# A graph-attention layer on one core: full-height bias and selector matmuls, a second pair of score banks, eight unread matmuls a tile

## The chip, the cores and the metric

The kernel runs on one core of a Trainium2 chip. The metric is the device time of one execution in microseconds, from launch to end. The profile's span is the time from the first to the last instruction of the program and stands a little below it.

## The reference

`x` has 100000 rows of 256 columns; there are 25000 edges, sorted by `dst`. Per row `h = relu(layernorm(x))`; then one graph-attention layer with 8 heads of 32 columns, a residual, a layer norm and a two-layer network:

```python
xp = (h @ W).reshape(n, H, HD)
e = leaky_relu(a_src[src] + a_dst[dst], 0.2)      # edges and one self-loop per row
ex = exp(e - segment_max(e, dst)[dst])
alpha = ex / (segment_sum(ex, dst)[dst] + 1e-16)
out = segment_sum(alpha * xp[src], dst)
r = out + bias + h
hn = layernorm(r) * ln_g + ln_b
x + relu(hn @ W1 + b1) @ W2 + b2
```

## The kernel before, in words

All five engines run a program of their own (`nc.Block()`), in order, and wait for one another on semaphores. `pipeline` calls an engine's `step` once for each tile; inside a step `at(k)` is the tile k places back, so one step does different phases of different tiles. There are three stages after a short set-up, each with 196 tiles.

**First stage (lines 304 to 535).** A tile is 512 rows of `x`, as 128 partitions with 4 rows each (Q = 4). VectorE takes the statistics, GpSimd the inverse root, ScalarE makes `h` (L491). TensorE turns it (L507), ScalarE and VectorE copy it out as a high and a low fp32r part (L484, L378). For each of the 4 quarters TensorE multiplies with W and the attention columns in six matmuls of 272 columns (L517: three products of high and low parts, two halves of the contraction), and adds the bias with a seventh, L519: `ones_rows` against `bias_rows`, which have two partitions, the bias's high and low part. ScalarE copies the four banks out (L475). SyncE stores one buffer `ev` twice, columns 0 to 272 to `xp_rows` and 16 to 288 to `state_rows` (L342, L343), and loads `x` up to eight tiles ahead (L329). Every fourth tile the masks of equal `dst` among neighbouring edges are made and stored.

**Second stage (lines 538 to 861).** A tile is 128 columns of the edge list: edge `c` of each partition's run of 196 edges. GpSimd gathers by indirect DMA the source row (L661), the destination's score (L662) and the destination's state row `old` (L650), and stores `new` back (L638). Edges of one destination that stand in different partitions of a tile are joined by mask matmuls; a store not yet visible is made good by links to the two tiles before (L739, L740, L748, L751, with m32). In every step:

- TensorE: pS, the sums of weights (L734) and of the states linked (L739, L740); six bf16 matmuls of 512 columns into `pK`, which nothing reads (L742, called fillers here); pF, the old row plus linked rows (L746, L748, L751), in one of two banks; the selectors, pG (L764, L765): for two heads, `apart` (minus a large number where the edges don't belong together) plus the scores picked by `pick` out of `sT`, each of which has 16 partitions, two matmuls a bank; in every fourth step the transposes of scores (L772); then pV, the weighted sum of rows (L779).
- VectorE: L794 (state so far, needs `old` and pS), L803, L805, L811 (`new`, from kept and pV of the tile before), L823 to L833 (gains and weight), L837 (weighed), L839 (kept, from pF), L845 (the maximum over the pair of banks pG, 1024 columns), and in every fourth step L852 to L860 (scores of four tiles ahead).
- GpSimd, in this order: store L638 (waits for L811), gather L650, gathers L661 and L662.

The selectors of a group of four tiles are spread over four steps, two heads in each; before each the matmuls wait until L845 has read the pair (L760, L761).

**Third stage (lines 864 to 1090).** Tiles of 512 rows again. GpSimd adds h and the message (L1004) and x and b2 (L1007), ScalarE normalizes (L1025, L1050), TensorE turns (L1065), multiplies with W1 in twelve matmuls of 512 columns (L1087) with a bias matmul from two partitions behind each six (L1089), and with W2 in 24 of 256 (L1075).

Of the kernel before, what the change touches and what calls it, by code (L numbers as in the profile page):

```python
# [55 lines left out]
def gat_kernel(nc, x, src, dst, w, att_src, att_dst, bias, ln_g, ln_b, w1, b1, w2, b2, out):  # L56
# [24 lines left out]
    with ExitStack() as whole:  # L81
# [31 lines left out]
        power_col = sb("power_col", [P, 1], BF16)  # L113
        pick = sb("pick", [A2, H, P], F32R)
        wx = [sb(f"wx{k}", [P, KC, DX], F32R) for k in range(2)]
        w1p = [sb(f"w1p{k}", [P, KC, D], F32R) for k in range(2)]
        w2p = [sb(f"w2p{k}", [P, KC, D], F32R) for k in range(2)]
        b1_rows = sb("b1_rows", [2, D], F32R)
        bias_rows = sb("bias_rows", [2, D], F32R)
        ones_rows = sb("ones_rows", [2, CH], F32R)  # L120
        b2b = sb("b2b", [P, D])
# [12 lines left out]
        with ExitStack() as st:  # L134
# [9 lines left out]
            lbcol = sb("lbcol", [P, KC], F32, st)  # L144
            row_f = sb("row_f", [2, 2, D], F32, st)
            row_high = sb("row_high", [2, 2, D], F32R, st)
            row_low = sb("row_low", [2, 2, D], F32, st)
            row_part = sb("row_part", [2, 2, D], F32, st)
            ones_f = sb("ones_f", [2, CH], F32, st)
            zero = sb("zero", [P, 2, DS], F32, st)  # L150
            pickf = sb("pickf", [A2, H, P], F32, st)
            poweri = sb("poweri", [P, 2], I32, st)
# [14 lines left out]
            @block.sync  # L167
            def _(sp):
                by_row = "(c p) n -> p c n"
                for k, v in enumerate((bias, b1)):  # L170
                    sp.dma_start(row_f[:, k], v.rearrange("(a n) -> a n", a=1).broadcast_to([2, D])).then_inc(loaded, 16)
                sp.dma_start(wf[:], w.rearrange(by_row, p=P)).then_inc(loaded, 16)
                sp.dma_start(w1f[:], w1.rearrange(by_row, p=P)).then_inc(loaded, 16)
                sp.dma_start(w2f[:], w2.rearrange(by_row, p=P)).then_inc(loaded, 16)
                for k, a in enumerate((att_src, att_dst)):
                    sp.dma_start(att[:, k], a.rearrange("(a h) d -> a (h d)", a=1).broadcast_to([P, D])).then_inc(loaded, 16)
                sp.dma_start(b2b[:], b2.rearrange("(a n) -> a n", a=1).broadcast_to([P, D])).then_inc(loaded, 16)
                for col, v in ((gcol, ln_g), (lbcol, ln_b)):
                    for c in range(KC):
                        sp.dma_start(col[:, c:c + 1], v[c * P:(c + 1) * P].rearrange("(p a) -> p a", a=1)).then_inc(loaded, 16)  # L180
                sp.wait_ge(padded, 2)
                for tile, v in ((s_in, src), (d_in, dst)):
                    sp.dma_start(tile[0:FULL, :], v[0:FULL * C].rearrange("(p t) -> p t", t=C)).then_inc(indexed, 16)
                    sp.dma_start(tile[FULL:P, 0:REST], v[FULL * C:E].rearrange("(p t) -> p t", p=1)).then_inc(indexed, 16)
                sp.wait_ge(padded, 3)
                sp.dma_start(state_rows[N:NS, :].rearrange("(p r) n -> p r n", r=2), zero[:]).then_inc(zeroed, 16)
                sp.wait_ge(zeroed, 16)
# [28 lines left out]
            def _(dve):  # L216
# [27 lines left out]
                dve.wait_ge(turned0, 1)  # L244
                nc.vector.tensor_tensor(row_f[:, 1], pb[0:2, 0, 0:D], row_f[:, 1], ALU.add).then_inc(folded, 1)
                dve.wait_ge(folded, 6)
                nc.vector.tensor_copy(row_high[:], row_f[:]).then_inc(folded, 1)
                dve.wait_ge(folded, 7)
                nc.vector.tensor_tensor(row_low[:], row_f[:], row_high[:].bitcast(F32), ALU.subtract)
                nc.vector.tensor_scalar(row_part[:], row_high[:].bitcast(F32), ident[0:2, 0:1], None, ALU.mult).then_inc(folded, 1)  # L250
                dve.wait_ge(folded, 8)
                for k, rows_of in enumerate((bias_rows, b1_rows)):
                    nc.vector.scalar_tensor_tensor(rows_of[:], row_low[:, k], ident[0:2, 1:2], row_part[:, k], ALU.mult, ALU.add)

# [6 lines left out]
            @block.tensor  # L261
            def _(pe):
                pe.wait_ge(loaded, 16 * 12)
                for c in range(KC):
                    ins = nc.tensor.matmul(pb[0:2, 0, 0:D], lbcol[:, c:c + 1].broadcast_to([P, 2]), w1f[:, c],
                                           start=(c == 0), stop=(c == KC - 1))
                ins.then_inc(turned0, 1)
# [270 lines left out]
        with ExitStack() as st:  # L538
# [7 lines left out]
            score_parts = sb("score_parts", [P, 4, A2], F32R, st)  # L546
            sT = sb("sT", [A2, 2, 512], F32R, st)
            apart = sb("apart", [P, 2, 512], BF16, st)
# [16 lines left out]
            pE = ps("pE", [P, 512], st)  # L565
            pG = ps("pG", [P, 2, 4, P], st)
            pS = ps("pS", [P, 512], st)
            pV = ps("pV", [P, 512], st)
            pK = ps("pK", [P, 512], st)
            pF = [ps(f"pF{k}", [P, 512], st) for k in range(2)]  # L570

# [6 lines left out]
            s_turned = sem("s_turned", st)  # L578
            sT_ready = sem("sT_ready", st)
            apart_ready = sem("apart_ready", st)  # L580
            spread_out = sem("spread_out", st)
# [101 lines left out]
            @block.scalar  # L683
            def _(act):
                def step(at):
                    c, u, v, z = at(12), at(5), at(10), at(11)
# [25 lines left out]
                    if u.live and u.slot(4) == 0:  # L712
                        k = u.slot(16) // 4
                        act.wait_ge(s_turned, u.n + 4)
                        if u.after(8):
                            act.wait_ge(spread_out, u.n - 4)
                        nc.scalar.activation(sT[:, k % 2], pE[0:A2], ACT.Copy).then_inc(sT_ready, 4)
                        act.wait_ge(mask_in[k], (u.n - 4 * k) + 16)
                        nc.scalar.activation(apart[:, k % 2], mks[:, k, 0].rearrange("p t n -> p (t n)"), ACT.Copy, bias=-FAR, scale=FAR).then_inc(apart_ready, 4)
# [3 lines left out]
            def _(pe):  # L723
                def step(at):
                    c, u = at(12), at(5)
                    if c.live:
# [8 lines left out]
                        if c.after(1):  # L735
# [4 lines left out]
                            nc.tensor.matmul(pS[:, 0:A2], m32[:, k, 1], new[:, k1, D:DS], start=not c.after(2), stop=True).then_inc(state_linked, 1)  # L740
                        for _ in range(6):
                            nc.tensor.matmul(pK[:].rearrange("p (t n) -> p t n", t=4), identb[:], identb[:].rearrange("p (t n) -> p t n", t=1).broadcast_to([P, 4, P]), start=True, stop=True)  # L742
                        if c.after(2):
                            pe.wait_ge(kept_made, c.n - 1)
                        pe.wait_ge(old_landed[k], 4 * (c.n - k) + 16)
                        ins = nc.tensor.matmul(pF[j][:, 0:D], ident[:], old[:, k, 0:D], start=True, stop=not c.after(1))  # L746
                        if c.after(2):
                            nc.tensor.matmul(pF[j][:, 0:D], m32[:, k, 2], new[:, k2, 0:D], start=False, stop=False)  # L748
                        if c.after(1):
                            pe.wait_ge(new_made, c.n)  # L750
                            ins = nc.tensor.matmul(pF[j][:, 0:D], m32[:, k, 1], new[:, k1, 0:D], start=False, stop=True)  # L751
                        ins.then_inc(row_linked, 1)
                    for i in range(4):
                        q = at(6 + i)
                        if q.live and q.slot(4) == 0:
# [3 lines left out]
                            pe.wait_ge(sT_ready, q.n + 4)  # L759
                            if q.after(4) or i > 0:  # L760
                                pe.wait_ge(largest, q.n + i)  # L761
                            for h in range(2):
                                whole_bank = pG[:, h].rearrange("p t n -> p (t n)")
                                nc.tensor.matmul(whole_bank, identb[:], apart[:, k], start=True, stop=False)  # L764
# [17 lines left out]
            @block.vector  # L782
            def _(dve):
                def step(at):
                    b, c, u, z = at(13), at(12), at(5), at(11)
# [32 lines left out]
                    if c.live:  # L818
# [19 lines left out]
                        dve.wait_ge(row_linked, c.n + 1)  # L838
                        nc.vector.tensor_tensor(per_head(kept[:, j]), per_head(pF[j][:, 0:D]), widened(gain[:, j, 0]), ALU.mult).then_inc(kept_made, 1)  # L839
                    for i in range(4):  # L840
                        q = at(7 + i)
                        if q.live and q.slot(4) == 0:
                            s = q.slot(16)
                            dve.wait_ge(spread_out, q.n + i + 1)
                            nc.vector.tensor_reduce(stt[:, s:s + 4, 2, 2 * i:2 * i + 2].rearrange("p t h -> p h t"), pG[:], AX_X, ALU.max).then_inc(largest, 1)  # L845
                    if u.live and u.slot(4) == 0:
# [267 lines left out]
```

## Time and profile before

| | |
|---|---|
| median of 3 runs | 4542.84 us (4500.58 to 4560.39) |
| profiled execution | 4542.05 us |
| its span | 4540.2 us |
| TensorE matmul busy | 4063.1 us (89%) |
| VectorE, ScalarE, GpSimd busy | 2651.5, 2375.8, 2259.1 us |
| mean granted TensorE clock | 0.915 |

How to read the rows below. PE is TensorE (matmuls), PEld its weight loads, DVE VectorE, ACT ScalarE, POOL GpSimd; L519 is line 519 of the kernel. A row of the timeline has start and length in us, engine, line, operation, out<-in, rows*columns of the weights and the shape of the moving operand, how many instructions were merged, and in brackets the idle time before and who ended it. A matmul's length includes its way through the array, so in a stream the distance from start to start is shorter. An fp32 matmul shows as two. A row of the windows has the stretch, its length, the busy time (and count) of PE, PEld, DVE, ACT and POOL, the granted TensorE clock as a share of full speed, the busy share of the 16 DMA engines, and GB/s. A row of the groups has the count, then busy us and the mean length of one in ns, then the engine's idle time ahead of them.

### The profile page before, as it was taken

What the parts mean: (1) busy time and instruction counts of PE and PEld (TensorE: products, weight loads), DVE (VectorE), ACT (ScalarE), POOL (GpSimd) and SP (SyncE); (2) the same over time, 40 slices, a digit from 0 to 9 for tenths busy, and PEclk for the clock granted to TensorE, in tenths of its full rate; (3) what the DMA queues carried; (4) which work ended last, traced back from release to release, by engine and by line L of the source; (5) the groups of instructions that cost most, each with busy time, mean ns of one, the idle gap of its engine ahead of it and who ended that gap; (6) DMA issues with size and microseconds to landing.
All of it is one profiled execution on the core that took longest, in us unless ns stands there. A gap on an engine that the chain in (4) does not pass through costs nothing. (4 is left out here: it accounts for less than half of the span.)

```text
span 4540.2 us, 84519 instructions
## 1 busy us (share of the span) xinstructions
PE 4063.1 (89%) x21652; PEld 2990.2 (66%) x21748; DVE 2651.5 (58%) x8372; ACT 2375.8 (52%) x5441; POOL 2259.1 (50%) x2471
## 2 busy tenths in 40 slices
PE   7999999999777777777777777759999999999999
PEld 5888888888644444444444444437777777777777
DVE  6666666666434444444444444447777777777776
ACT  5777777777511111111111111148888888888885
POOL 2222222222244444444444444367778777787774
PEclk9999999999967788877778788879999999999999
DMA  6888888888712222221222222145555555565553
GB/s 204 288 289 285 287 287 286 287 288 286 248 50 58 62 59 63 63 58 54 58 59 59 63 63 59 47 155 203 205 205 208 206 205 203 204 208 206 203 205 117
DMA packets 446113, 753.80 MB, mean 166 GB/s; under 512 B 36762, under 2 KB 339228, under 8 KB 445980
## 3 DMA queue, kind: packets, MB, share of 16 engines
q1 hardware_dynamic: 411484, 669.69, 43.7%
q0 software_dynamic: 34496, 82.74, 6.5%
q14 instruction: 99, 0.81, 0.1%
q8 instruction: 34, 0.56, 0.1%
HBM read 384.33 MB, written 367.97 MB: 166 GB/s over the span
## 5 line engine op out<-in xcount | busy, mean ns | idle before, releaser
L517 PE MATMUL p<-wx,hT 128*128 128x272 f32 x4704 | 798.4, 306 | 0.0
L517 PEld LDWEIGHTS p<-wx,hT 128*128 128x128 f32 x4704 | 629.9, 189 | 75.6 <-issue 0.2
L1087 PE MATMUL p<-nT,w1p 128*128 128x512 f32 x2352 | 637.4, 407 | 3.1 <-DVE uT L951 3.1
L1075 PE MATMUL p<-w2p,uT 128*128 128x256 f32 x4704 | 599.4, 284 | 0.9 <-DVE y L981 0.9
L638 POOL DMA_INDIRECT state_rows<-new,taken_r x196 | 197.8, 1009 | 772.6 <-DVE weight L833 453.1
L691 ACT ACTIVATE stt<-pS 128x8 f32<-128x8 f32 x196 | 34.7, 177 | 1044.5 <-DVE stt L794 1036.5
L1075 PEld LDWEIGHTS p<-w2p,uT 128*128 128x128 f32 x4704 | 564.7, 189 | 1.5 <-issue 1.5
L456 POOL TENSOR_TENSOR norm<-ven,half 128x4 f32<-128x4 f32 x196 | 202.5, 1033 | 718.8 <-issue 712.1
L1004 POOL TENSOR_TENSOR r<-hs_,msg 128x1024 f32<-128x1024 f32 x196 | 468.7, 2391 | 118.6 <-issue 75.5
L1087 PEld LDWEIGHTS p<-nT,w1p 128*128 128x128 f32 x2352 | 415.2, 189 | 123.4 <-issue 51.9
L951 DVE SCALAR_TENSOR_TENSOR uT<-p,uT 128x512 fp32r<-128x512 f32 x392 | 270.8, 691 | 355.6 <-ACT uT L1034 355.6
L1007 POOL TENSOR_TENSOR xb<-xs_,b2b 128x1024 f32<-128x1024 f32 x196 | 465.6, 2376 | 0.0
L378 DVE TENSOR_TENSOR hT<-pt,hT 128x512 fp32r<-128x512 f32 x392 | 252.4, 686 | 341.3 <-ACT hT L484 341.3
L794 DVE TENSOR_TENSOR stt<-old,pS 128x16 f32<-128x16 f32 x195 | 33.4, 171 | 675.0 <-PE pS L740 650.6
L742 PE MATMUL pK<-identb 128*128 128x512 bf16 x1176 | 421.2, 514 | 0.0
L1050 ACT ACTIVATE hs_<-xs_,norm_ 128x256 f32<-128x256 f32 x784 | 406.1, 597 | 26.9 <-DMA xs_<-in_x 22.5
L491 ACT ACTIVATE hs<-xs,norm 128x256 f32<-128x256 f32 x784 | 405.7, 595 | 14.6 <-DVE norm L385 14.6
L1025 ACT ACTIVATE rn<-r,nmn,rsn 128x256 f32<-128x256 f32 x784 | 406.1, 594 | 8.9 <-DVE nmn L973 8.7
L475 ACT ACTIVATE ev<-p 128x272 f32<-128x272 f32 x784 | 286.3, 391 | 232.2 <-PE p L519 232.2
L1034 ACT ACTIVATE uT<-p 128x512 fp32r<-128x512 f32 x392 | 234.0, 597 | 302.5 <-PE p L1089 281.7
L764 PE MATMUL pG<-apart,identb 128*128 128x512 bf16 x296 | 125.8, 425 | 252.7 <-DVE stt L845 251.4
L764 PEld LDWEIGHTS pG<-apart,identb 128*128 128x128 bf16 x392 | 37.9, 97 | 464.7 <-DVE stt L845 253.9
(147 smaller groups left out, 7541.9 us busy)
## 6 DMA issues: line engine op xcount, KB each, us to landing
xp_rows<-ev SPq DMA_DIRECT2D x196, 544.0 KB, 3.4
state_rows<-ev SPq DMA_DIRECT2D x196, 544.0 KB, 4.8
xs<-in_x SPq DMA_DIRECT2D x196, 512.0 KB, 5.3
xs_<-in_x SPq DMA_DIRECT2D x196, 512.0 KB, 3.4
msg<-state_rows SPq DMA_DIRECT2D x196, 512.0 KB, 5.1
out<-y SPq DMA_DIRECT2D x196, 512.0 KB, 3.2
mask_rows<-mk SPq DMA_DIRECT2D x49, 384.0 KB, 2.4
mks<-mask_rows SPq DMA_DIRECT2D x49, 384.0 KB, 3.4
```

Source lines behind the costliest of these rows:

```text
L378: nc.vector.tensor_tensor(hT[1][:, j, c], pt[:, c], hT[0][:, j, c].bitcast(F32), ALU.subtract).then_inc(hT_low, 1)
L475: ins = nc.scalar.activation(ev[:, k, q, 0:DX], p1[:, q, 0:DX], ACT.Copy)
L491: ins = nc.scalar.activation(hs[:, j, q], xs[:, k, q], ACT.Relu, bias=norm[:, j, 1, q:q + 1], scale=norm[:, j, 0, q:q + 1])
L517: nc.tensor.matmul(p1[:, q, 0:DX], hT[d][:, j, c, q * P:(q + 1) * P], wx[e][:, c], start=(n == 0 and c == 0), stop=False)
L742: nc.tensor.matmul(pK[:].rearrange("p (t n) -> p t n", t=4), identb[:], identb[:].rearrange("p (t n) -> p t n", t=1).broadcast_to([P, 4, P ...
L951: nc.vector.scalar_tensor_tensor(uT[1][:, j, c], p2[:, c], 0.0, uT[0][:, j, c].bitcast(F32), ALU.max, ALU.subtract).then_inc(uT_low, 1)
L1004: pool.tensor_tensor(r[:, k], hs[:, a.slot(2)], msg[:, k], ALU.add).then_inc(r_made, 1)
L1007: pool.tensor_tensor(xb[:, a.slot(8)], xs[:, k], b2b[:].rearrange("p (a n) -> p a n", a=1).broadcast_to([P, Q, D]), ALU.add).then_inc(xb_m ...
L1025: ins = nc.scalar.activation(rn[:, j, q], r[:, k, q], ACT.Identity, bias=nmn[:, k, q:q + 1], scale=rsn[:, k, q:q + 1])
L1050: ins = nc.scalar.activation(hs[:, j, q], xs[:, k, q], ACT.Relu, bias=norm[:, k, 1, q:q + 1], scale=norm[:, k, 0, q:q + 1])
L1075: ins = nc.tensor.matmul(p3[:, q // 2, (q % 2) * D:(q % 2 + 1) * D], uT[d][:, j, c, q * P:(q + 1) * P], w2p[e][:, c], start=(n == 0 and c ...
L1087: nc.tensor.matmul(p2[:, o_], w1p[e][:, c, o_ * P:(o_ + 1) * P], nT[d][:, j, c], start=(n == 0 and c == 0), stop=False)
```

## The change

- `pick`, `bias_rows`, `b1_rows`, `ones_rows` and `sT`, with the tiles that they are made from, get all 128 partitions; the rows past 2 or 16 hold zeros on one side. So L519, L765 and L1089 become 128-row matmuls. `sT` is cleared once by VectorE at the stage's start, ScalarE waits for that (`sT_cleared`) and writes partitions 0 to 15 as before.
- `pG` is two pairs of banks, used in turn. The selectors of step i wait for the reduction two back, not for the last.
- `pF` is one bank instead of two, and `pK` is gone: the fillers, now eight, write `pF` before `old` does. They wait for `kept_made` of the tile before, one tile later than the old wait, and that wait stands ahead of the fillers.
- `ev` and both stores stay.

The diff, cut to its core:

```diff
-        pick = sb("pick", [A2, H, P], F32R)
+        pick = sb("pick", [P, H, P], F32R)
...
-        b1_rows = sb("b1_rows", [2, D], F32R)
-        bias_rows = sb("bias_rows", [2, D], F32R)
-        ones_rows = sb("ones_rows", [2, CH], F32R)
+        b1_rows = sb("b1_rows", [P, D], F32R)
+        bias_rows = sb("bias_rows", [P, D], F32R)
+        ones_rows = sb("ones_rows", [P, CH], F32R)
...
-                    sp.dma_start(row_f[:, k], v.rearrange("(a n) -> a n", a=1).broadcast_to([2, D])).then_inc(loaded, 16)
+                    sp.dma_start(row_f[:, k], v.rearrange("(a n) -> a n", a=1).broadcast_to([P, D])).then_inc(loaded, 16)
...
-            sT = sb("sT", [A2, 2, 512], F32R, st)
+            sT = sb("sT", [P, 2, 512], F32R, st)
...
-            pG = ps("pG", [P, 2, 4, P], st)
+            pG = [ps(f"pG{k}", [P, 2, 4, P], st) for k in range(2)]
             pS = ps("pS", [P, 512], st)
             pV = ps("pV", [P, 512], st)
-            pK = ps("pK", [P, 512], st)
-            pF = [ps(f"pF{k}", [P, 512], st) for k in range(2)]
+            pF = ps("pF", [P, 512], st)
...
-                        for _ in range(6):
-                            nc.tensor.matmul(pK[:].rearrange("p (t n) -> p t n", t=4), identb[:], ...)
+                        if c.after(1):
+                            pe.wait_ge(kept_made, c.n)
+                        for _ in range(8):
+                            nc.tensor.matmul(pF[:].rearrange("p (t n) -> p t n", t=4), identb[:], ...)
+                        pe.wait_ge(old_landed[k], 4 * (c.n - k) + 16)
+                        ins = nc.tensor.matmul(pF[:, 0:D], ident[:], old[:, k, 0:D], start=True, stop=not c.after(1))
                         if c.after(2):
-                            pe.wait_ge(kept_made, c.n - 1)
-                        pe.wait_ge(old_landed[k], 4 * (c.n - k) + 16)
-                        ins = nc.tensor.matmul(pF[j][:, 0:D], ident[:], old[:, k, 0:D], start=True, stop=not c.after(1))
...
-                            if q.after(4) or i > 0:
-                                pe.wait_ge(largest, q.n + i)
+                            if q.after(4) or i > 1:
+                                pe.wait_ge(largest, q.n + i - 1)
                             for h in range(2):
-                                whole_bank = pG[:, h].rearrange("p t n -> p (t n)")
+                                whole_bank = pG[i % 2][:, h].rearrange("p t n -> p (t n)")
...
+                nc.vector.memset(sT[:].bitcast(F32), 0.0).then_inc(sT_cleared, 1)
```

## Rows read from the trace of the kernel before

**Rows 1.** Windows: one stretch in each of the three stages.

```profile
200.00:1100.00 900.00, 900.00 (x5941) 734.13 (x5940) 599.98 (x2122) 653.43 (x1487) 209.40 (x447) 1.00 0.86 286
1400.00:2900.00 1500.00, 1177.28 (x4236) 714.28 (x4323) 664.32 (x2289) 261.25 (x994) 683.38 (x775) 0.81 0.22 60
3200.00:4200.00 1000.00, 1000.00 (x5995) 794.36 (x5993) 719.41 (x1956) 806.93 (x1565) 799.16 (x652) 1.00 0.59 206
```

**Rows 2.** Groups by line: 200 to 1100, 1400 to 2900, 3200 to 4200 us.

```profile
L519 PE MATMUL p<-bias_rows,ones_rows 2*128 2x256 f32 x595 | 226.3, 380 | 0.0
...
L811 DVE TENSOR_TENSOR new<-kept,pV 128x256 f32<-128x256 f32 x173 | 71.5, 413 | 0.0
...
L1087 PE MATMUL p<-nT,w1p 128*128 128x512 f32 x1572 | 422.5, 404 | 0.0
```

**Rows 3.** Timeline of the first stage, TensorE matmuls, then a weight load.

```profile
703.08 0.38 PE L519 MATMUL p<-bias_rows,ones_rows 2*128 2x256 f32 x1
703.39 1.02 PE L517 MATMUL p<-wx,hT 128*128 128x272 f32 x6
704.34 0.38 PE L519 MATMUL p<-bias_rows,ones_rows 2*128 2x256 f32 x1
...
701.82 0.18 PEld L519 LDWEIGHTS p<-bias_rows,ones_rows 2*128 2x128 f32 x1 [0.15 <-issue]
```

**Rows 4.** Timeline of the third stage, TensorE.

```profile
3503.74 3.05 PE L1075 MATMUL p<-w2p,uT 128*128 128x256 f32 x24
3506.62 1.56 PE L1087 MATMUL p<-nT,w1p 128*128 128x512 f32 x6
3508.12 0.50 PE L1089 MATMUL p<-ones_rows,b_rows 2*128 2x512 f32 x1
...
3510.56 1.09 PE L1065 MATMUL pt_<-ident,rn 128*128 128x128 f32 x8
```

**Rows 5.** Windows of 1 us in the first stage.

```profile
706.00:707.00 1.00, 1.00 (x19) 1.00 (x20) 0.00 (x0) 0.40 (x1) 0.22 (x1) 1.00 1.03 355
```

**Rows 6.** Timeline of a second-stage tile, full clock: TensorE, VectorE, GpSimd.

```profile
1607.66 1.46 PE L742 MATMUL pK<-identb 128*128 128x512 bf16 x6
...
1612.40 0.39 PE L764 MATMUL pG<-apart,identb 128*128 128x512 bf16 x1 [1.99 <-DVE stt L845]
...
1607.92 0.17 DVE L794 TENSOR_TENSOR stt<-old,pS 128x16 f32<-128x16 f32 x1 [2.92 <-PE pS L740]
...
1608.69 0.41 DVE L811 TENSOR_TENSOR new<-kept,pV 128x256 f32<-128x256 f32 x1
...
1611.13 1.22 DVE L845 TENSOR_REDUCE stt<-pG 128x8 f32<-128x1024 f32 x1
...
1610.17 1.00 POOL L638 DMA_INDIRECT state_rows<-new,taken_r  x1 [2.16 <-DVE gain L829]
1611.47 0.97 POOL L650 DMA_INDIRECT old<-state_rows,taken_r  x1 [0.31 <-issue]
```

**Rows 7.** Windows over two second-stage tiles.

```profile
1607.90:1615.20 7.30, 5.31 (x25) 3.23 (x24) 3.57 (x12) 1.21 (x5) 3.96 (x5) 1.00 0.22 61
1807.00:1817.20 10.20, 8.55 (x25) 4.94 (x24) 3.72 (x13) 1.18 (x5) 3.86 (x4) 0.67 0.15 42
```

**Rows 8.** Instructions of the tile old, 1400 to 2900 us.

```profile
DMA to landing us min/median/max: 2.8/2.9/4.0
```

**Rows 9.** Timeline of the second stage's last tiles, TensorE.

```profile
2967.99 0.67 PE L746 MATMUL pF<-old,ident 128*128 128x256 f32 x2 [1.02 <-DMA old<-state_rows,taken_r]
...
2970.28 0.70 PE L779 MATMUL pV<-weighed,m 128*128 128x256 f32 x2 [0.74 <-DVE weighed L837]
...
2973.88 0.67 PE L746 MATMUL pF<-old,ident 128*128 128x256 f32 x2 [1.03 <-DMA old<-state_rows,taken_r]
```

**Rows 10.** Timeline of VectorE in every fourth tile's step.

```profile
1821.68 1.22 DVE L845 TENSOR_REDUCE stt<-pG 128x8 f32<-128x1024 f32 x1
...
1823.70 0.19 DVE L860 TENSOR_TENSOR score_parts<-score,score_parts 128x32 fp32r<-128x32 f32 x1
```

More of the change, by code:

```diff
@@ L144, in gat_kernel @@
             lbcol = sb("lbcol", [P, KC], F32, st)
[L145 to L149, printed above, removed]
+            row_f = sb("row_f", [P, 2, D], F32, st)
+            row_high = sb("row_high", [P, 2, D], F32R, st)
+            row_low = sb("row_low", [P, 2, D], F32, st)
+            row_part = sb("row_part", [P, 2, D], F32, st)
+            ones_f = sb("ones_f", [P, CH], F32, st)
             zero = sb("zero", [P, 2, DS], F32, st)
-            pickf = sb("pickf", [A2, H, P], F32, st)
+            pickf = sb("pickf", [P, H, P], F32, st)
             poweri = sb("poweri", [P, 2], I32, st)
@@ L244, in _ @@
                 dve.wait_ge(turned0, 1)
-                nc.vector.tensor_tensor(row_f[:, 1], pb[0:2, 0, 0:D], row_f[:, 1], ALU.add).then_inc(folded, 1)
+                nc.vector.tensor_tensor(row_f[:, 1], pb[:, 0, 0:D], row_f[:, 1], ALU.add).then_inc(folded, 1)
                 dve.wait_ge(folded, 6)
@@ L249, in _ @@
                 nc.vector.tensor_tensor(row_low[:], row_f[:], row_high[:].bitcast(F32), ALU.subtract)
-                nc.vector.tensor_scalar(row_part[:], row_high[:].bitcast(F32), ident[0:2, 0:1], None, ALU.mult).then_inc(folded, 1)
+                nc.vector.tensor_scalar(row_part[:], row_high[:].bitcast(F32), ident[:, 0:1], None, ALU.mult).then_inc(folded, 1)
                 dve.wait_ge(folded, 8)
                 for k, rows_of in enumerate((bias_rows, b1_rows)):
-                    nc.vector.scalar_tensor_tensor(rows_of[:], row_low[:, k], ident[0:2, 1:2], row_part[:, k], ALU.mult, ALU.add)
+                    nc.vector.scalar_tensor_tensor(rows_of[:], row_low[:, k], ident[:, 1:2], row_part[:, k], ALU.mult, ALU.add)
             @block.scalar
@@ L264, in _ @@
                 for c in range(KC):
-                    ins = nc.tensor.matmul(pb[0:2, 0, 0:D], lbcol[:, c:c + 1].broadcast_to([P, 2]), w1f[:, c],
+                    ins = nc.tensor.matmul(pb[:, 0, 0:D], lbcol[:, c:c + 1].broadcast_to([P, P]), w1f[:, c],
                                            start=(c == 0), stop=(c == KC - 1))
@@ L579, in gat_kernel @@
             sT_ready = sem("sT_ready", st)
+            sT_cleared = sem("sT_cleared", st)
             apart_ready = sem("apart_ready", st)
@@ L684, in _ @@
             def _(act):
+                act.wait_ge(sT_cleared, 1)
                 def step(at):
@@ L716, in step @@
                             act.wait_ge(spread_out, u.n - 4)
-                        nc.scalar.activation(sT[:, k % 2], pE[0:A2], ACT.Copy).then_inc(sT_ready, 4)
+                        nc.scalar.activation(sT[0:A2, k % 2], pE[0:A2], ACT.Copy).then_inc(sT_ready, 4)
                         act.wait_ge(mask_in[k], (u.n - 4 * k) + 16)
@@ L740, in step @@
                             nc.tensor.matmul(pS[:, 0:A2], m32[:, k, 1], new[:, k1, D:DS], start=not c.after(2), stop=True).then_inc(state_linked, 1)
-                        for _ in range(6):
-                            nc.tensor.matmul(pK[:].rearrange("p (t n) -> p t n", t=4), identb[:], identb[:].rearrange("p (t n) -> p t n", t=1).broadcast_to([P, 4, P]), start=True, stop=True)
-                        if c.after(2):
-                            pe.wait_ge(kept_made, c.n - 1)
-                        pe.wait_ge(old_landed[k], 4 * (c.n - k) + 16)
-                        ins = nc.tensor.matmul(pF[j][:, 0:D], ident[:], old[:, k, 0:D], start=True, stop=not c.after(1))
-                        if c.after(2):
-                            nc.tensor.matmul(pF[j][:, 0:D], m32[:, k, 2], new[:, k2, 0:D], start=False, stop=False)
+                        if c.after(1):
+                            pe.wait_ge(kept_made, c.n)
+                        for _ in range(8):
+                            nc.tensor.matmul(pF[:].rearrange("p (t n) -> p t n", t=4), identb[:], identb[:].rearrange("p (t n) -> p t n", t=1).broadcast_to([P, 4, P]), start=True, stop=True)
+                        pe.wait_ge(old_landed[k], 4 * (c.n - k) + 16)
+                        ins = nc.tensor.matmul(pF[:, 0:D], ident[:], old[:, k, 0:D], start=True, stop=not c.after(1))
+                        if c.after(2):
+                            nc.tensor.matmul(pF[:, 0:D], m32[:, k, 2], new[:, k2, 0:D], start=False, stop=False)
                         if c.after(1):
                             pe.wait_ge(new_made, c.n)
-                            ins = nc.tensor.matmul(pF[j][:, 0:D], m32[:, k, 1], new[:, k1, 0:D], start=False, stop=True)
+                            ins = nc.tensor.matmul(pF[:, 0:D], m32[:, k, 1], new[:, k1, 0:D], start=False, stop=True)
                         ins.then_inc(row_linked, 1)
@@ L838, in step @@
                         dve.wait_ge(row_linked, c.n + 1)
-                        nc.vector.tensor_tensor(per_head(kept[:, j]), per_head(pF[j][:, 0:D]), widened(gain[:, j, 0]), ALU.mult).then_inc(kept_made, 1)
+                        nc.vector.tensor_tensor(per_head(kept[:, j]), per_head(pF[:, 0:D]), widened(gain[:, j, 0]), ALU.mult).then_inc(kept_made, 1)
                     for i in range(4):
@@ L844, in step @@
                             dve.wait_ge(spread_out, q.n + i + 1)
-                            nc.vector.tensor_reduce(stt[:, s:s + 4, 2, 2 * i:2 * i + 2].rearrange("p t h -> p h t"), pG[:], AX_X, ALU.max).then_inc(largest, 1)
+                            nc.vector.tensor_reduce(stt[:, s:s + 4, 2, 2 * i:2 * i + 2].rearrange("p t h -> p h t"), pG[i % 2][:], AX_X, ALU.max).then_inc(largest, 1)
                     if u.live and u.slot(4) == 0:
```

## The prediction

> **What bounds the kernel now.** I read the windows by stage first, then the groups of instructions by line, then timelines inside each stage. The windows [rows 1] split the time in three. In the first stage TensorE is busy all 900 us at full clock, with the DMA engines at 0.86. In the third it is busy all 1000 us at full clock; ScalarE and GpSimd stand near 80%, DMA at 0.59. In the second it is busy 1177 of 1500 us, the granted clock averages 0.81 and no other engine passes half. So TensorE bounds the outer stages, and something that goes round in a circle bounds the middle one. Tile times follow from counts [rows 2]: L519 runs four times a tile, 900 x 4 / 595 = 6.05 us; L811 once, 1500 / 173 = 8.67 us; L1087 twelve times, 1000 x 12 / 1572 = 7.63 us. There are 196 tiles in each stage.
>
> **Part 1, full-height bias rows, first stage.** In the timeline [rows 3] a two-row L519 starts at 703.08 and the next L517 at 703.39: 0.31 us for 256 columns. The six L517 behind it take 0.95. The two-row weight load starts only with its own matmul, after an idle 0.15: it isn't loaded under the matmul before it, and neither is the one behind it. What full-height matmuls cost in a row, the third stage shows [rows 4]: 24 L1075 of 256 columns in 3506.62 - 3503.74 = 2.88 us, 0.12 each; by columns 0.1275 for the 272 of L517. A quarter then costs 6 x 0.1275 + 0.12 = 0.885 instead of 1.26; a tile loses 4 x 0.375 = 1.50 us of TensorE time and needs 4.55.
>
> That is not all gained. The transfers take 0.86 x 6.05 = 5.20 us of all DMA engines per tile, and in the windows of a burst [rows 5] the share is 1.03: the engines are really full then, and no faster TensorE shortens that. Bounds for the tile: 5.20 and 6.05 (no gain). I take 5.35, near the floor, since the transfers are issued tiles ahead and bursts do run at full share. Gain 0.70 x 196 = 137 us.
>
> **Part 2, full-height bias rows, third stage.** The timeline [rows 4] has L1087, L1089, L1087, L1089 from 3506.62 to 3510.56: 3.94 us for 14 matmuls of 512 columns. Inside a group of six, one costs (1.56 - 0.40) / 5 = 0.232 us, with 0.40 for the last one's own length [rows 2]. Fourteen make 3.25, so 0.69 us a tile goes, and TensorE needs 6.94. ScalarE and GpSimd have 0.81 x 7.63 = 6.2 and 6.1 us of work a tile [rows 1], so TensorE stays the bound, though closely. Bounds: 6.94, and 7.63. I take the lower, 0.69 x 196 = 135 us.
>
> Here a rule speaks against the change. The row: two rows of weights, 0.18 us, and a matmul that costs 0.31 instead of 0.12 from start to start [rows 3]. The Trainium skill, "TensorE: Matmul & The Clock Gate", section "LDWEIGHTS (loading the stationary operand)", says that only the columns of a weight load matter, not its height, and its table of small matmuls that one with K=32 takes as long as one with K=128. By that rule parts 1 and 2 are worth nothing; by the row they are worth 272 us.
>
> **Part 3, second pair of banks, second stage.** At full clock [rows 6] TensorE stands idle 1.99 us before L764 until the reduction L845 (1.22 us, at 1611.13) has read the one pair pG. With two pairs it waits for the reduction of the step before, which is long done. What is late next? TensorE itself is busy 5.31 us in such a tile of 7.30 [rows 7]. It gains two more fillers, (1.46 - 0.39) / 5 = 0.214 each [rows 6], and loses some 0.5 on two selector matmuls by the step of parts 1 and 2 (bounds 0 and 0.6): 5.2 us. That is not the bound either. The circle through the state rows is: L794 at 1607.92, L811 at 1608.69, the store L638 at 1610.17, the gather L650 at 1611.47 [rows 6], its landing 2.9 later (median; 2.8 to 4.0) [rows 8], and L794 of the next tile about 0.1 behind that. 0.77 + 1.48 + 1.30 + 2.9 + 0.1 = 6.55 us. The last tiles of the stage, which have no selectors and no other gathers, show that circle bare [rows 9]: L746 at 2967.99 and at 2973.88, 5.89 us apart, each after some 1.02 us idle for the landing. So 5.89 and 7.5 (the sum with the longest landing, 4.0) are the bounds.
>
> **Part 4, what the tile costs then.** In every fourth step the transposes L772 need L860, which VectorE issues behind the reduction; it ends 0.99 us after it, at 1823.89 against 1822.90 [rows 10]. Now the wait for the reduction covers this. Afterwards TensorE waits for it alone: the landing + 0.1 + 3.21 (L794 to L845) + 1.22 + 0.99 = 5.5, then the pV pair (0.70) [rows 9] and about as much again of small matmuls, 6.9 instead of 6.55: 0.1 a tile. Landings above the median and some time at half clock after that wait add another 0.1. I take 6.75. Gain (8.67 - 6.75) x 195 = 374 us.
>
> **The clock.** The 8.67 us is a mixture. A tile at granted clock 1.00 takes 7.30 us, one at 0.67 takes 10.20 [rows 7]. Tiles with 6 us of dense matmuls in the other stages never lost it; here the clock falls with the two-microsecond waits. With those gone from three steps of four, with two more fillers and with selectors over all rows, I expect it near 1.0. The last tiles kept it with waits of 1.02 and 0.74 us [rows 9].
>
> **Smaller edits.** One pF instead of two adds a wait for kept_made ahead of the fillers. Behind it on TensorE stand the fillers, the pF matmuls and all the rest of the step, for which VectorE's L839 waits. But L839 ends before the reduction starts at 3.21 after L794, and TensorE comes to that wait after selectors and pV, so nothing; without that cover it would be under 1.22 us, the reduction. The fillers write the same bank, ahead of old: they lie under the landing's wait of 1.02 [rows 9], and two more use 0.43 of it. The set-up with 128 rows, the wider broadcasts and the memset of sT run once: the column counts stay. I take 1 us; were each of a dozen instructions to cost a reduction's 1.22 more [rows 6], 15, and below zero nothing.
>
> **Sum.** The profiled execution took 4542.05 us (span 4540.2), which is the median of the runs within 1 us. 4542 - 137 - 135 - 374 + 1 = 3897. I forecast 3900 us.
>
> **The rivals.**
> - Height has no effect on the load: a two-row matmul also closes its accumulation, and the 0.31 us could belong to that. Parts 1 and 2 then gain nothing. Against it: the 24 L1075 close four accumulations and still take 0.12 each [rows 4]. 3897 + 272 = 4169. The Trainium skill's rule, weighed above, comes to the same.
> - The first stage doesn't get past its DMA rate: tile still 6.05. For it: 286 GB/s is steady there; against: the share is 0.86 and TensorE waits for nothing. 3897 + 137 = 4034.
> - The gather lands later when tiles follow faster, as at the far end of [rows 8]: tile 7.5. 3897 + 0.75 x 195 = 4043.
> - The clock still falls. At half level TensorE needs twice its 5.2 us, 10.4 a tile; in a third of the tiles, (10.4 + 2 x 6.75) / 3 = 7.97: 3897 + 1.22 x 195 = 4135.
> - Slower: the height does nothing for the load or for the clock, and the fillers become the burden. TensorE then needs 5.31 + 0.43 = 5.74 us at full clock, 11.5 at half, and at half clock it is the bound. With share p of tiles there, 11.5 p + 6.75 (1 - p) passes 8.67 at p = 0.41. At p = 0.6 it is 9.6: 4542 + 0.93 x 195 = 4723. For it: 0.81 already means about 0.38 of the time at half level. Against: a TensorE that is dense at half level should get its clock back, as the tiles at 1.00 show.
>
> **How the numbers follow.** Forecast 0.66; DMA rate 0.10; later landing 0.08; clock falls 0.08; height without effect 0.05; slower 0.03. Range 3815 to 4090: down to 5.20 in the first stage (29 us) and 6.5 in the second (50 us), up past the two cases at 4040; that leaves out the last three, 0.16. A measurement of this kernel tells some 2% from no change. All cases but the last are faster by over that; for combinations of them I leave 0.03 within 2%. Faster 0.94, same 0.03, slower 0.03.
>
> **What would show it.** L519 to L517 at 0.12 us from start to start, L1089 to L1087 at 0.23; DMA share 0.95 or more in the first stage; tiles of 5.35, 6.75 and 6.94 us; granted clock above 0.95 in the second stage; the wait of L764 for the reduction gone, and TensorE's waits there for DMA old. A first-stage tile of 6 us with cheap bias matmuls would mean the DMA case; dear bias matmuls the rule; a second stage with tiles of 10 us the clock.

## The result, and the profile after

After takes 3767.85 us (median of 4; 3764.25 to 3771.89), before 4533.83 in the same comparison; the ratio is 0.8314, 95% interval 0.8256 to 0.8372: 17% faster. The forecast was 3900 in a range from 3815 to 4090. The sign and every stage's direction were right, and the time lies 47 us below the range.

The windows of after, one stretch in each stage, in the columns of [rows 1]:

```profile
100.00:950.00 850.00, 817.13 (x6888) 786.30 (x6887) 691.33 (x2451) 719.62 (x1719) 243.69 (x517) 1.00 1.04 352
1200.00:2200.00 1000.00, 880.09 (x3938) 541.65 (x4011) 565.19 (x1963) 224.12 (x852) 590.21 (x669) 0.92 0.28 78
2700.00:3500.00 800.00, 800.00 (x5316) 723.28 (x5314) 637.12 (x1733) 692.22 (x1388) 712.66 (x577) 1.00 0.66 228
```

TensorE is still never idle in the third stage. In the first it now has gaps, and the DMA engines show a share of 1.04 and 352 GB/s. In the second the clock has gone from 0.81 to 0.92 (0.93 over the whole stage).

For exact tile times I take the first and the last start of one line of each stage, which the view of one line gives; after L519, L815 (L811 before) and L1093 (L1089 before):

```profile
L519 PE MATMUL p<-bias_rows,ones_rows x784: 276/280/415, 41.7 to 1001.6; 128*128 128x256 f32 x196
...
L815 DVE TENSOR_TENSOR new<-kept,pV x196: 406/414/422, 1053.1 to 2350.8; 128x256 f32<-128x256 f32 x196
...
L1093 PE MATMUL p<-ones_rows,b_rows x392: 392/392/628, 2397.5 to 3754.1; 128*128 128x512 f32 x196
```

The same view of before gives 40.7 to 1225.3, 1283.7 to 2977.0 and 3023.9 to 4529.0. Divided by 195 tile distances:

| us a tile | before | forecast | after | gain, x 195 | forecast gain |
|---|---|---|---|---|---|
| first stage | 6.07 | 5.35 | 4.92 | 225 | 137 |
| second stage | 8.68 | 6.75 | 6.66 | 396 | 374 |
| third stage | 7.72 | 6.94 | 6.96 | 148 | 135 |

The spans differ by 4540.2 - 3765.1 = 775.1 us; the three rows make 769. Of the 129 us that the forecast gain of 646 lacked, 88 are in the first stage.

**The bias matmuls.** The timeline of TensorE in the first stage and in the third; these rows answer to [rows 3] and [rows 4]:

```profile
501.57 1.01 PE L517 MATMUL p<-wx,hT 128*128 128x272 f32 x6 [0.65 <-ACT ev L475]
502.42 0.28 PE L519 MATMUL p<-bias_rows,ones_rows 128*128 128x256 f32 x1
502.54 0.93 PE L517 MATMUL p<-wx,hT 128*128 128x272 f32 x6
...
3004.57 1.55 PE L1091 MATMUL p<-nT,w1p 128*128 128x512 f32 x6
3005.97 0.39 PE L1093 MATMUL p<-ones_rows,b_rows 128*128 128x512 f32 x1
3006.20 1.55 PE L1091 MATMUL p<-nT,w1p 128*128 128x512 f32 x6
```

In before the L1087 behind the two-row L1089 of [rows 4] stood here:

```profile
3508.54 1.66 PE L1087 MATMUL p<-nT,w1p 128*128 128x512 f32 x6
```

L519 to the next L517 is 0.12 us (502.42 to 502.54), where it was 0.31. L1093 to L1091 is 0.23 (3005.97 to 3006.20), where it was 0.42 (3508.12 to 3508.54). And the wait in front of them is gone too: six L1091 come to their L1093 in 1.40 us (3004.57 to 3005.97) instead of 1.50 (3506.62 to 3508.12), and all seven take 1.63 us, 7 x 0.233.

**What bounds the first stage now.** The first of those rows has idle time before it, 0.65 us for ScalarE's copy L475. The chain of waits of the first stage tells what that copy waits for:

```profile
ACT ev L475 <- DMA state_rows<-ev: 128.9, 170, 1.7
```

The copy can't have its buffer until a store of the tile four before has landed. This points to the DMA engines as the bound; more_stores below tests it.

**The second stage.** One tile of GpSimd and VectorE, then TensorE in every fourth step; compare [rows 6] and [rows 10]:

```profile
1604.53 1.00 POOL L638 DMA_INDIRECT state_rows<-new,taken_r  x1 [2.09 <-DVE weight L837]
1605.84 0.98 POOL L650 DMA_INDIRECT old<-state_rows,taken_r  x1 [0.31 <-issue]
...
1608.71 0.17 DVE L798 TENSOR_TENSOR stt<-old,pS 128x16 f32<-128x16 f32 x1 [1.77 <-DMA old<-state_rows,taken_r]
1609.48 0.41 DVE L815 TENSOR_TENSOR new<-kept,pV 128x256 f32<-128x256 f32 x1
...
2235.51 0.58 PE L767 MATMUL pG<-sT,pick 128*128 128x512 f32 x1
2238.40 0.61 PE L774 MATMUL pE<-ident,score_parts 128*16 128x128 f32 x4 [2.30 <-DVE score_parts L864]
```

The gather L650 starts at 1605.84; L798 (L794 before) starts 2.87 later, and it has waited 1.77 us for just that landing. That is the circle that the prediction named; in the waits of the second stage it stands with 100 of 148 tiles:

```profile
DVE stt L798 <- DMA old<-state_rows,taken_r: 194.2, 100, 3.6
```

In the fourth step the transposes L774 come 2.89 us behind the start of the last selector, having waited for the scores.

### The profile page after: what moved, and what is told of

It reads as the page before. It is cut to its first block and busy times, and to the rows that moved or that the text cites. A ratio compares the mean times of both kernels' runs of the same rounds, so it can differ in the third digit from the quotient of the medians.

```text
span 3765.1 us, 85140 instructions
## 1 busy us (share of the span) xinstructions
PE 3455.1 (92%) x22044; PEld 2843.2 (76%) x22140; DVE 2645.4 (70%) x8373; ACT 2298.1 (61%) x5441; POOL 2268.9 (60%) x2471
## 5 line engine op out<-in xcount | busy, mean ns | idle before, releaser
L517 PE MATMUL p<-wx,hT 128*128 128x272 f32 x4704 | 713.1, 292 | 24.1 <-ACT ev L475 24.1
L517 PEld LDWEIGHTS p<-wx,hT 128*128 128x128 f32 x4704 | 634.6, 189 | 34.7 <-ACT ev L475 33.9
L1091 PE MATMUL p<-nT,w1p 128*128 128x512 f32 x2352 | 612.2, 396 | 6.2 <-DVE uT L955 6.2
L1091 PEld LDWEIGHTS p<-nT,w1p 128*128 128x128 f32 x2352 | 430.2, 189 | 93.1 <-issue 6.4
L746 PE MATMUL pF<-identb 128*128 128x512 bf16 x1568 | 425.4, 420 | 0.0
L450 POOL TENSOR_SCALAR ven<-mvn 128x4 f32<-128x4 f32 x196 | 44.7, 228 | 534.2 <-DVE mvn L370 534.2
L361 DVE BATCH_NORM_STATS2 sta<-xs 128x6 f32<-128x256 f32 x784 | 275.5, 414 | 115.5 <-DMA xs<-in_x 112.5
L475 ACT ACTIVATE ev<-p 128x272 f32<-128x272 f32 x784 | 250.0, 403 | 140.4 <-DMA state_rows<-ev 135.9
L985 DVE TENSOR_TENSOR y<-p,xb 128x512 f32<-128x512 f32 x392 | 269.3, 688 | 48.7 <-PE p L1079 48.7
L746 PEld LDWEIGHTS pF<-identb 128*128 128x128 bf16 x1568 | 169.1, 117 | 171.4 <-issue 56.3
```

The costliest lines, as they stand in the source:

```text
L361: ins = nc.vector.bn_stats(sta[:, j, q], xs[:, k, q])
L517: nc.tensor.matmul(p1[:, q, 0:DX], hT[d][:, j, c, q * P:(q + 1) * P], wx[e][:, c], start=(n == 0 and c == 0), stop=False)
L746: nc.tensor.matmul(pF[:].rearrange("p (t n) -> p t n", t=4), identb[:], identb[:].rearrange("p (t n) -> p t n", t=1).broadcast_to([P, 4, P ...
L985: nc.vector.tensor_tensor(y[:, j, 2 * c:2 * c + 2], p3[:, c].rearrange("p (q n) -> p q n", q=2), xb[:, k, 2 * c:2 * c + 2], ALU.add).then_ ...
L1091: nc.tensor.matmul(p2[:, o_], w1p[e][:, c, o_ * P:(o_ + 1) * P], nT[d][:, j, c], start=(n == 0 and c == 0), stop=False)
```

## The experiments

"Tile" is the first-to-last distance above over 195; the clock is the granted one of the second stage, over the same distance.

**One part at a time.** Three kernels, each the change or before with one part:

```diff
# bias_height: before, and only
-        b1_rows = sb("b1_rows", [2, D], F32R)
-        bias_rows = sb("bias_rows", [2, D], F32R)
-        ones_rows = sb("ones_rows", [2, CH], F32R)
+        b1_rows = sb("b1_rows", [P, D], F32R)
+        bias_rows = sb("bias_rows", [P, D], F32R)
+        ones_rows = sb("ones_rows", [P, CH], F32R)
...
# selector_height: before, and only
-        pick = sb("pick", [A2, H, P], F32R)
+        pick = sb("pick", [P, H, P], F32R)
-            sT = sb("sT", [A2, 2, 512], F32R, st)
+            sT = sb("sT", [P, 2, 512], F32R, st)
...
+                nc.vector.memset(sT[:].bitcast(F32), 0.0).then_inc(sT_cleared, 1)
# banks: after, with both of these undone
```

> Before, with the bias rows (L519, L1089) of 128 partitions and nothing else changed. Theory H (a weight load of few rows isn't overlapped with the matmul before it): first stage from 6.08 to 4.92 us a tile, bound by the DMA engines at 350 GB/s, third from 7.72 to 6.96, second unchanged at 8.5 to 8.8; time near 4540 - 225 - 148 = 4167. Theory R (the height doesn't matter, the gain of the two outer stages came with some other edit): time within 2% of before.

> Before, with pick and sT of 128 partitions and nothing else changed. The outer stages keep 6.08 and 7.72. In the second stage the load theory H shortens four selector matmuls by 0.5 us a tile at full clock, all of it behind the reduction and so on the circle: 8.7 to 8.2 from that alone. If rows that carry zeros also count as activity for the clock, it rises from 0.81 to over 0.9 and the tile falls to about 6.9; if the clock takes no note of the height, it stays near 0.8. Time 4440 by the load alone, 4190 with the clock.

> After, with all heights undone: two pairs of banks, one pF, eight fillers, but bias rows of 2 and selectors of 16 partitions. Outer stages 6.08 and 7.72. Second stage: if the circle through the state rows decides, TensorE's 5.7 us at full clock still fit under it and the tile is 6.7 to 6.9 (time 4160); if TensorE is pushed to half clock, it needs 11 us there and the tile is 8 or more (time 4400 or more).

| | time, us | ratio to before (95%) | first | second | third | clock |
|---|---|---|---|---|---|---|
| bias_height | 4164.93 | 0.918 (0.912 to 0.925) | 4.92 | 8.65 | 6.96 | 0.81 |
| selector_height | 4144.03 | 0.913 (0.907 to 0.919) | 6.08 | 6.68 | 7.71 | 0.98 |
| banks | 4157.50 | 0.916 (0.910 to 0.921) | 6.08 | 6.75 | 7.72 | 0.93 |
| after | 3767.85 | 0.831 (0.826 to 0.837) | 4.92 | 6.66 | 6.96 | 0.93 |

The bias rows carry both outer stages alone, to within 3 us of what was expected; the rule that height doesn't matter is out. The second stage is the surprise: the selectors' height alone brings it to 6.68, the banks with the fillers alone to 6.75, and both together to 6.66. They are two ways to one end. The next run makes that direct.

What the height does to the selectors, the timelines of TensorE at full clock show, before (the rows behind those of [rows 6]) and then selector_height:

```profile
1613.88 0.70 PE L779 MATMUL pV<-weighed,m 128*128 128x256 f32 x2
...
1619.41 0.39 PE L764 MATMUL pG<-apart,identb 128*128 128x512 bf16 x1 [1.65 <-DVE stt L845]
```

```profile
1613.09 0.38 PE L767 MATMUL pG<-apart,identb 128*128 128x512 bf16 x1 [1.74 <-DVE stt L850]
1613.12 0.58 PE L768 MATMUL pG<-sT,pick 128*128 128x512 f32 x1
...
1614.00 0.59 PE L782 MATMUL pV<-weighed,m 128*128 128x256 f32 x2
```

From the first selector to pV it is 0.91 us (1613.09 to 1614.00), where before took 1.48 (1612.40 to 1613.88). The 0.57 us lie on the circle of the one pair of banks, which took 7.01 us at full clock (1612.40 to 1619.41). The rest of the way from 8.68 to 6.68 goes with the clock.

**All heights, no second pair.** heights_only is before with the edits of bias_height and selector_height.

> Before, with all the heights of the change (bias rows and selectors) and without its banks, single pF and fillers. If the selectors' height alone brought the second stage to the circle's 6.6 to 6.7 us, as its tile of 6.68 when made alone says, this equals after: 3765 to 3785. If the second pair of banks has a share of its own, it stays 1% or more above after, over 3805.

3781.24 us (3772.21 to 3791.99), ratio 0.834 (0.829 to 0.840), against 0.831 (0.826 to 0.837) of after: the intervals overlap. Second stage 6.68, clock 0.98. The second pair, the single pF and the two fillers more bring 13 us of the 766 by the medians, and that isn't clear of the intervals. The rows of selector_height say how: its waits from 1400 to 2400 us are

```profile
PE pG L767 <- DVE stt L850: 197.5, 111, 2.5
DVE stt L799 <- DMA old<-state_rows,taken_r: 184.3, 77, 3.8
DVE stt L799 <- PE pS L743: 161.0, 71, 3.9
```

while before, from 1400 to 2900 us, had

```profile
DVE stt L794 <- PE pS L740: 584.2, 170, 5.0
```

The wait for the reduction is all there, 1.8 us a time (1.7 in before). But it no longer decides alone. In before VectorE waited for the sums pS, which stand behind that wait on TensorE, in 170 of 173 tiles; now it waits for them in 71 and for the landing in 77. The two circles are of nearly one length. And the clock stays at 0.98 in spite of that wait; TensorE is idle for 27% of a stretch of 600 us:

```profile
1400.00:2000.00 600.00, 440.13 (x2173) 294.74 (x2218) 337.89 (x1172) 133.30 (x507) 353.19 (x401) 0.98 0.28 78
```

**Which heights.** rows_64_32 takes 64 rows for the bias in the first stage and 32 in the third:

```diff
-  nc.tensor.matmul(p1[:, q, A2:DX], ones_rows[:, 0:P], bias_rows[:], ...)
+  nc.tensor.matmul(p1[:, q, A2:DX], ones_rows[0:64, 0:P], bias_rows[0:64], ...)
...
-  nc.tensor.matmul(p2[:, o_], b1_rows[:, o_ * P:(o_ + 1) * P], ones_rows[:], ...)
+  nc.tensor.matmul(p2[:, o_], b1_rows[0:32, o_ * P:(o_ + 1) * P], ones_rows[0:32], ...)
```

> After, with the bias matmuls over 64 rows in the first stage and 32 rows in the third (the rows left out hold zeros). If any height under 128 keeps the weight load from overlapping, a bias matmul costs 0.31 us from start to start in the first stage and 0.42 in the third, and the tiles go back to 6.08 and 7.72. If only heights that fill less than some part of the array do, 64 rows may cost 0.12 and 32 rows 0.42.

The timeline of TensorE in both stages:

```profile
700.20 0.38 PE L519 MATMUL p<-bias_rows,ones_rows 64*128 64x256 f32 x1
700.51 1.01 PE L517 MATMUL p<-wx,hT 128*128 128x272 f32 x6
...
3503.77 0.50 PE L1093 MATMUL p<-ones_rows,b_rows 32*128 32x512 f32 x1
3504.19 1.66 PE L1091 MATMUL p<-nT,w1p 128*128 128x512 f32 x6
```

0.31 us for 64 rows, 0.42 for 32: the same as for two. The tiles are 6.07 and 7.72 again, the time 4146.73 (one run; the second stage, which was not touched, has 6.72 in it where after has 6.66). Half the array's rows are as dear as two.

**The first stage's bound.** more_stores adds one store a tile:

```diff
+    more_rows = nc.dram_tensor("more_rows", [N, DX], F32, kind="Internal").ap()
...
+  sp.dma_start(rows(more_rows, o, 0, DX), ev[:, k, :, 0:DX]).then_inc(rows_out[k], 16)
...
```

> After, with one more store of the same 544 KB of ev in the first stage, into a tensor of its own that nothing reads. If the DMA engines bound the first stage of after at 350 GB/s, 544 KB more take 1.6 us more a tile, 4.92 to 6.5, and the time rises by 310 to 4080. If TensorE or a chain of waits bounds it, the tile stays at 4.92 and the time at 3770.

4097.66 us (one run); first stage 6.56, the others as in after. Its windows:

```profile
200.00:1100.00 900.00, 701.84 (x5440) 657.94 (x5440) 547.36 (x1938) 568.52 (x1360) 193.33 (x408) 0.96 1.06 347
```

A third more bytes, a third more time (6.56 / 4.92 = 1.33), at nearly the rate of after, 347 GB/s for 352. The DMA theory held, TensorE's didn't.

**The fillers.** fill0 is after without the loop of eight matmuls (L745 and L746 taken out).

> After, without the eight fillers. If the fillers are what holds the clock up in the second stage, it falls to 0.5 to 0.6 there, where TensorE's other 3.5 us become 7: tile 7 to 8, time 3850 to 4050. If the full-height selectors are enough, the clock stays over 0.9 and the tile stays at 6.6, since the circle through the state rows sets it; time 3760.

3778.45 us (one run), second stage 6.71; both theories missed. The clock does fall, though not to 0.5 or 0.6: its windows show 0.79 against 0.92,

```profile
1200.00:2200.00 1000.00, 743.51 (x2793) 513.17 (x2792) 559.33 (x1947) 222.41 (x845) 583.17 (x660) 0.79 0.28 77
```

but without fillers TensorE has so little to do that it fits under the circle at the lower clock as well. Here the eight matmuls bring at most 11 us, and even that isn't shown: 6.71 is also what rows_64_32 had with its second stage as in after (6.72).

**The wait for the scores.** scores_early moves VectorE's block of L856 to L864 from the end of its step to the start, where it waits for `old` in any case.

> After, with VectorE's four score instructions (L852 to L860 of before) moved from the end of the step to its start, where VectorE waits for the landing of old. Theory of part 4 (TensorE waits for them in every fourth step, up to 2.9 us, and the clock falls after it): the wait goes, the clock rises from 0.92 to 0.98 or more, the tile falls from 6.66 to 6.4, time 3720. If that wait costs nothing but idle time, the time stays at 3768.

3726.53 us (3725.40 to 3726.77), ratio 0.821 (0.816 to 0.826); second stage 6.44, clock 1.00:

```profile
1200.00:2200.00 1000.00, 880.25 (x4153) 507.06 (x4150) 581.90 (x2042) 232.80 (x886) 610.25 (x692) 1.00 0.29 80
```

So most of what the clock lacks in after goes with this one wait of TensorE, and part 4 of the prediction is right; it costs 6.66 - 6.44 = 0.22 us a tile, as forecast (0.1 and 0.1).

**The circle.** gather_first swaps two blocks of GpSimd's step:

```diff
 # GpSimd, one step
-  store new (waits for new_made of its tile)
-  gather old (waits for the store of three tiles before it)
+  gather old (waits for the store of three tiles before it)
+  store new (waits for new_made of its tile)
   gather xg, gather ag
```

The gather waits for the same stores as before; rows of a tile whose store is still out are made good by the links.

> After, with the gather of old issued ahead of the store of new in GpSimd's step; the gather's own wait (for the store of the tile before) stays. Circle theory: the gather no longer stands behind L815, so the circle of 6.5 us opens, and the tile falls to what GpSimd's four indirect DMAs (4 x 1.28) and TensorE (5.2) need, 5.3 to 5.7; time 3560. Rival: the tile is set by TensorE's and VectorE's chain in any case, and stays above 6.4; time over 3720.

3585.78 us (3568.07 to 3587.42), ratio 0.789 (0.784 to 0.794); second stage 5.73, the outer stages unchanged. The circle was the bound: cutting it gives 0.92 us a tile on top of after, which no edit to the matmuls here had reached.

**Both, with two pairs of banks and with one.** gather_scores is after with both moves; gather_scores_onepair is heights_only with both; gather_scores_fill4 has four fillers.

> After (two pairs of banks), with the gather of old ahead of the store and the scores at the step's start. Both circles open: tile 5.1 to 5.3, set by GpSimd's four indirect DMAs (5.1) and TensorE (4.95 with eight fillers); time 3485, clock near 1.0. If the two edits don't add up (3586 and 3727 alone), 3560.

> heights_only, with the gather of old ahead of the store and the scores at the step's start. With one pair of banks a second circle stands behind the first: reduction, selectors, pV, pS, fillers, pF, kept, reduction; 7.1 us at full clock before, 0.5 less by the height: 6.6. Theory of two circles: opening the one through the state rows gives little here, tile 6.4 to 6.6, time 3720 to 3770. Rival (only the state rows count): tile 5.2 to 5.5, time 3480 to 3540.

> gather_scores with four fillers instead of eight. GpSimd still needs 5.1 us; TensorE has 4.1 at full clock. If the clock stays up, the time equals gather_scores within 1% (a little lower if TensorE set the tile); if it falls, TensorE needs 8.2 there and the time rises by 100 or more.

| | time, us | ratio to before (95%) | second stage | clock |
|---|---|---|---|---|
| gather_scores | 3510.45 | 0.774 (0.770 to 0.778) | 5.34 | 1.00 |
| gather_scores_onepair | 3733.14 | 0.823 (0.817 to 0.828) | 6.46 | 1.00 |
| gather_scores_fill4 | 3515.52 | 0.775 (0.770 to 0.780) | 5.37 | 1.00 |

GpSimd in gather_scores, one step:

```profile
1701.81 0.95 POOL L641 DMA_INDIRECT old<-state_rows,taken_r  x1 [0.30 <-DVE weight L852]
1703.07 0.99 POOL L650 DMA_INDIRECT state_rows<-new,taken_r  x1 [0.30 <-issue]
1704.36 0.97 POOL L661 DMA_INDIRECT xg<-xp_rows,taken_x  x1 [0.30 <-issue]
1705.63 0.94 POOL L662 DMA_INDIRECT ag<-xp_rows,taken_x  x1 [0.30 <-issue]
1706.88 0.94 POOL L641 DMA_INDIRECT old<-state_rows,taken_r  x1 [0.30 <-DVE new L844]
```

Its four transfers stand one behind the other, each begun 0.30 us after the last: 5.07 us from one L641 to the next, which is now a floor. The mean tile is 5.34; TensorE is not what adds the 0.27, since with four fillers less the tile is 5.37 and the clock no lower. What adds it isn't shown. With one pair of banks the same moves leave 6.46; the waits from 1400 to 2000 us say why:

```profile
PE pG L767 <- DVE stt L865: 157.6, 92, 2.0
```

There the second circle holds: reduction, selectors, pV, pS, fillers, pF, kept, reduction. The second pair (with the single pF and the two fillers more, which weren't taken apart from it here) is worth 1.12 us a tile, but only once the circle through the state rows is cut; in the change as it was made, it is worth next to nothing. gather_scores is 6.8% below after and the fastest of all.

## Why the prediction was wrong

- **Part 1, the step that failed.** The term "0.70 x 196 = 137" is too small: 225. The loss of TensorE time was right (0.12 for 0.31), and so was that the DMA engines would take over. The floor under it was wrong: 0.86 x 6.05 = 5.20 us takes a share of 1.00 for the ceiling, and I took 5.35, a little over it. In after the share stands at 1.04 and 352 GB/s over 850 us. The very row that was cited, [rows 5], showed 1.03 and 355 GB/s. By bytes it gives 286 x 6.05 / 355 = 4.87, with 4.92 measured. more_stores shows that it is a rate that bounds there. The share is a poor measure of it: two more rows of the same view of before have

```profile
712.00:713.00 1.00, 1.00 (x10) 0.92 (x9) 0.00 (x0) 0.48 (x2) 0.23 (x1) 1.00 1.03 356
...
714.00:715.00 1.00, 1.00 (x7) 0.85 (x7) 1.00 (x4) 1.00 (x4) 0.00 (x0) 1.00 1.03 261
```

So one share goes with 356 and with 261 GB/s, and only the highest rate is near the bound. The Trainium skill, "DMA: Bandwidth & Descriptors", section "Specifications", gives about 358 GB/s as the limit of HBM for one core. The 352 of after lies just under it; that HBM is what limits here, no run shows. This term alone put the time outside the range, whose low end rested on 5.20: (5.20 - 4.92) x 196 = 55 us, and 3768 + 55 = 3823 would have been inside.
- **Part 2.** 6.94 forecast, 6.96 measured; the gain is 148 and not 135, since the tile before was 7.72 from first to last and not 7.63 by a count in a window.
- **The Trainium skill's rule**, "TensorE: Matmul & The Clock Gate", section "LDWEIGHTS (loading the stationary operand)", that height doesn't count: for the load's own length the trace agrees (182 ns for two rows, 188 for 128, medians of L519). For the distance between matmuls, which the page's table of small matmuls bears on, the trace doesn't agree: 0.31 against 0.12, also at 64 rows.
- **Part 3** had the right circle (6.55 us by the sum; in after L798 waits for the landing in 100 of 148 tiles of the window) and gave the credit to the wrong edit. I named the second pair as what removes the wait and let the selectors' height shorten TensorE by 0.5. By heights_only the height alone does it, wait and all. The second circle, the one through the single pair of banks, was never added up with the height in it: 7.01 - 0.57 = 6.44 us at full clock by the rows above, 6.46 measured in gather_scores_onepair. That is the length of the one through the state rows, 6.55 by the sum and 6.44 in scores_early. That the term of 374 us came out near 396 is luck in this: whichever edit opens that circle, the one through the state rows stands behind it.
- **Part 4** was right in place and in size (0.2), but I forecast a clock over 0.95 all the same, and it was 0.93, because of this wait.
- **The clock.** That "here the clock falls with the two-microsecond waits" is refuted as a cause by itself. selector_height keeps these waits and has 0.98. What differs from before is that two of the four selector matmuls between the waits now fill all rows, and that all four follow one another more closely (0.91 us for 1.48). banks, with 16-row selectors, no such wait and two fillers more, has 0.93. So either edit raises the clock. Whether the rows of zeros themselves count for it, or the time that they save, isn't shown: selector_height changes both. Fillers have a part too: 0.79 without, 0.92 with eight.
- **The smaller edits** cost nothing that can be seen: 775.1 - 769 = 6 us remain for set-up and the passages between stages, on the side of a gain.

## What to carry to other kernels

An fp32r matmul with fewer rows than 128 (2, 16, 32 and 64 were run) in a stream of full ones costs the wait in front of it and the one behind it, here 0.38 us a time in the outer stages (1.26 - 0.88 us a quarter, 0.76 / 2 a tile) and 0.28 at the selectors (0.57 / 2); pad it with zeros to the full height. For a ceiling of a transfer rate take the highest GB/s of a burst, and not what is missing to a share of 1. When a wait is removed, add up the other circles at once: two edits that each remove the same excess don't add, and one that seems idle (the second pair) can be worth 6% when the last circle is opened.

## What was not expected of the hardware

- Weights of 64 rows (at 256 columns) and of 32 rows (at 512) cost as much from start to start as weights of two: 0.31 and 0.42 us. What lies between 64 and 128 rows wasn't tried.
- The granted clock rose from 0.81 to 0.98 in the second stage by nothing but selectors padded with zeros to 128 rows, with TensorE busy 440.1 us of 600.
- A DMA share over 1: 1.04 for 850 us, 1.06 with a third more bytes, at 352 and 347 GB/s.
